# Splitting the softmax maxima after the transpose instead of before it, in a two-layer cross-attention kernel

### Which function is being tuned?

```python
scores = jnp.einsum('bhqd,bhkd->bhqk', q, k) * scale
scores = scores - scores.max(axis=-1, keepdims=True)
attn = jax.nn.softmax(scores, axis=-1)
y = jnp.einsum('bhqk,bhkd->bhqd', attn, v)
```

### Which lines change?

The negated maxima are written to `negm`, and ScalarE makes a second copy of them beside the first (`ms0`, `ms1`, the slots in which VectorE split them before). TensorE transposes the two whole copies at once, in the same 32x128 result. VectorE then reads the PSUM result twice: first it rounds it to float32r (`mhi`), then it computes `mhi * less_high + PSUM` into `mT`, where `less_high` is 0 for the 16 rows of the first copy and -1 for the 16 rows of the second. So the first 16 rows hold the rounded value and the last 16 the remainder. `less_high` is made once for each layer from the identity matrix. The split in SBUF (L583, L585) and its tile `mhl` are gone.

```diff
-        negm = sb("negm", [P, 2, MR // 2])
-        mhl = sb("mhl", [P, 2, 2, MR // 2], F32R)
+        negm = sb("negm", [P, 2, 2, MR // 2])
+        mhi = sb("mhi", [MR, P], F32R)
+        less_high = sb("less_high", [MR, 1])
...
-                            pe.wait_ge(sem["dve_m"], 4 * n + 2 * h + 2)
-                            pe.transpose(bank[f"mT{h}"][0:MR, 0, 0:P], mhl[:, h, :, :].bitcast(F32).rearrange("p c m -> p (c m)"),
+                            pe.wait_ge(sem["act_m"], 2 * n + h + 1)
+                            pe.transpose(bank[f"mT{h}"][0:MR, 0, 0:P], negm[:, h, :, :].rearrange("p c m -> p (c m)"),
...
+                        for n in due(f"ms{h}", i, k):
+                            act.wait_ge(sem["dve_s"], 16 * n + 8 * (h + 1))
+                            after(act, sem["pe_mT"], 2 * (n - 1) + h + 1)
+                            act.activation(negm[:, h, 1, :], negm[:, h, 0, :], ACT.Copy).then_inc(sem["act_m"], 1)
...
+            dve.tensor_reduce(less_high[:, :], ident[0:MR, MR // 2:MR], AX.X, ALU.add, negate=True).then_inc(sem["less"], 1)
...
                         if k % 8 == 0:
-                            after(dve, sem["dve_m"], 4 * (b - 1) + 2 * h + 2)
-                        dve.tensor_reduce(negm[:, h, :].rearrange("p (j t q) -> p j t q", j=HJ, t=KT)[:, j, :, qt], s_bank[k % 2][:, :, :],
+                            after(dve, sem["pe_mT"], 2 * (b - 1) + h + 1)
+                        dve.tensor_reduce(negm[:, h, 0, :].rearrange("p (j t q) -> p j t q", j=HJ, t=KT)[:, j, :, qt], s_bank[k % 2][:, :, :],
                                           AX.X, ALU.max, negate=True).then_inc(sem["dve_s"], 1)
                     for h in range(2):
-                        for n in due(f"ms{h}", i, k):
-                            dve.wait_ge(sem["dve_s"], 16 * n + 8 * (h + 1))
-                            after(dve, sem["pe_mT"], 2 * (n - 1) + h + 1)
-                            dve.tensor_copy(mhl[:, h, 0, :], negm[:, h, :]).then_inc(sem["dve_m"], 1)
-                            dve.wait_ge(sem["dve_m"], 4 * n + 2 * h + 1)
-                            dve.tensor_tensor(mhl[:, h, 1, :], negm[:, h, :], mhl[:, h, 0, :].bitcast(F32), ALU.subtract).then_inc(sem["dve_m"], 1)
                         for n in due(f"me{h}", i, k):
                             dve.wait_ge(sem["pe_mT"], 2 * n + h + 1)
                             after(dve, sem[f"m_load{h}"], 16 * n)
-                            dve.tensor_copy(mT[h][:, :], bank[f"mT{h}"][0:MR, 0, 0:P]).then_inc(sem["dve_mT"], 1)
+                            dve.tensor_copy(mhi[:, :], bank[f"mT{h}"][0:MR, 0, 0:P]).then_inc(sem["dve_mh"], 1)
+                            dve.wait_ge(sem["dve_mh"], 2 * n + h + 1)
+                            dve.scalar_tensor_tensor(out=mT[h][:, :], in0=mhi[:, :].bitcast(F32), scalar=less_high[:, 0:1],
+                                                     in1=bank[f"mT{h}"][0:MR, 0, 0:P], op0=ALU.mult, op1=ALU.add).then_inc(sem["dve_mT"], 1)
```

More of the change, by code:

```diff
@@ L169, in attention @@
         lo, hi = B * layer, B * (layer + 1)
-        sem = dict(sem, **core.sems(f"L{layer}", "b_load w_load wts rstd ones_set v_set bvx eo_set ones0 pe_bo bo"
+        sem = dict(sem, **core.sems(f"L{layer}", "b_load w_load wts less rstd ones_set v_set bvx eo_set ones0 pe_bo bo"
                                     + (" rot prod sum" if rope else " lora high_c pool_c")))
@@ L506, in step @@
                     for h in range(2):
+                        for n in due(f"ms{h}", i, k):
+                            act.wait_ge(sem["dve_s"], 16 * n + 8 * (h + 1))
+                            after(act, sem["pe_mT"], 2 * (n - 1) + h + 1)
+                            act.activation(negm[:, h, 1, :], negm[:, h, 0, :], ACT.Copy).then_inc(sem["act_m"], 1)
+                    for h in range(2):
                         for n in due(f"pe{h}", i, k):
@@ L542, in _ @@
             dve.memset(eo[:, :, :], 0.0).then_inc(sem["eo_set"], 1)
+            dve.tensor_reduce(less_high[:, :], ident[0:MR, MR // 2:MR], AX.X, ALU.add, negate=True).then_inc(sem["less"], 1)
+            dve.wait_ge(sem["less"], 1)
             dve.wait_ge(sem["rstd"], 1)
@@ L1235, in transformer @@
                         "pe_xT pe_q pe_k pe_v pe_s pe_t pe_pv pe_mT pe_o "
-                        "act_xT act_q act_k act_v act_p act_eo "
-                        "dve_xT dve_s dve_m dve_mT dve_rd dve_x dve_bn dve_st "
+                        "act_m act_xT act_q act_k act_v act_p act_eo "
+                        "dve_xT dve_s dve_mh dve_mT dve_rd dve_x dve_bn dve_st "
                         "pool_xn pool_y pool_yl pool_low high_kq high_y")
```

### Where does the old version spend its time?

How to read it: one execution, slowest core, us unless ns; L and a number is a source line. 1 busy time by engine, 2 the same in 40 slices (tenths; PEclk the granted TensorE clock), 3 DMA queues, 4 the chain that set the end, 5 groups by cost and what they waited for, 6 DMA issues and landing times. The chain is left out here.

```text
span 2085.6 us, 39506 instructions
## 1 busy us (share of the span) xinstructions
PE 1699.6 (81%) x13992; PEld 1295.0 (62%) x13992; DVE 1427.8 (68%) x2731; ACT 1204.1 (58%) x2061; POOL 830.5 (40%) x664
## 2 busy tenths in 40 slices
PE   0799999999999669668888888888889865984987
PEld 0567666776676358555666666666666544663887
DVE  5467777777777268536677777776777746675986
ACT  0166666666666369425555555555556545885875
POOL 0345444554453100154544455554555411221442
PEclk9789999999999679858888888888888877997999
DMA  6457666676666100255555565555556412456675
GB/s 188 93 134 154 151 152 149 158 155 158 145 145 133 29 15 0 70 102 117 127 124 128 127 130 123 121 119 132 120 122 137 102 39 101 204 221 282 227 258 201
DMA packets 152462, 281.25 MB, mean 135 GB/s; under 512 B 39888, under 2 KB 66128, under 8 KB 144080
## 3 DMA queue, kind: packets, MB, share of 16 engines
q1 hardware_dynamic: 152288, 278.96, 52.7%
HBM read 89.99 MB, written 59.77 MB: 72 GB/s over the span
## 5 line engine op out<-in xcount | busy, mean ns | idle before, releaser
L577 DVE TENSOR_REDUCE L_negm<-L_s_bank 128x2 f32<-128x512 f32 x1024 | 669.8, 684 | 408.0 <-PE L_s_bank L402 405.3
L505 ACT ACTIVATE L_prob<-L_t_bank 128x512 f32<-128x512 f32 x1024 | 572.3, 601 | 370.7 <-PE L_t_bank L418 361.7
L402 PE MATMUL L_s_bank<-L_kst,L_qst 48*128 48x256 f32 x2048 | 473.4, 342 | 121.2 <-DVE L_negm L577 111.3
L402 PEld LDWEIGHTS L_s_bank<-L_kst,L_qst 48*128 48x128 f32 x2048 | 321.9, 207 | 270.0 <-DVE L_negm L577 153.6
L418 PE MATMUL L_t_bank<-L_qst,L_kst 50*128 50x256 f32 x2048 | 461.6, 337 | 7.3 <-DMA L_qst<-L_mT 4.3
L418 PEld LDWEIGHTS L_t_bank<-L_qst,L_kst 50*128 50x128 f32 x2048 | 314.2, 205 | 23.5 <-ACT L_prob L505 11.2
L486 PE MATMUL L_eo<-L_prob,L_vext 128*17 128x256 f32 x4096 | 261.5, 392 | 5.4 <-ACT L_prob L505 5.3
L342 POOL TENSOR_TENSOR L_hl<-L_kq,L_hl 128x1024 fp32r<-128x1024 f32 x64 | 152.5, 2383 | 114.5 <-ACT L_hl L532 111.9
L296 POOL TENSOR_TENSOR L_kqr<-L_kqr,L_cs 128x1024 f32<-128x1024 f32 x32 | 75.6, 2362 | 268.6 <-DMA L_kqr<-L_kq 268.6
L1214 PE MATMUL G_acc<-G_w_out,G_hhl 128*128 128x256 f32 x1024 | 132.2, 288 | 45.5 <-DVE G_hhl L1183 45.3
L486 PEld LDWEIGHTS L_eo<-L_prob,L_vext 128*17 128x17 f32 x4096 | 105.5, 99 | 102.5 <-issue 9.7
(11 more groups left out here) (154 smaller groups left out, 2763.5 us busy)
## 6 DMA issues: line engine op xcount, KB each, us to landing
L_kst<-L_hl SPq DMA_DIRECT2D x384, 128.0 KB, 3.5
L_qst<-L_hl SPq DMA_DIRECT2D x384, 128.0 KB, 4.2
hidden_scratch<-G_hid SPq DMA_DIRECT2D x32, 1024.0 KB, 3.9
G_hid<-hidden_scratch SPq DMA_DIRECT2D x32, 1024.0 KB, 7.4
c_scratch<-L_cT SPq DMA_DIRECT2D x32, 512.0 KB, 3.1
L_rb<-r_scratch SPq DMA_DIRECT2D x64, 256.0 KB
L_cT<-c_scratch SPq DMA_DIRECT2D x32, 512.0 KB, 3.5
L_kqr<-L_kq SPq DMA_DIRECT2D x64, 256.0 KB, 4.6
```

The lines of the kernel that those rows point to most:

```text
L402: mm = pe.matmul(s_bank[k % 2][:, t, :], qst[n % 2][rows, j, t, P * qt:P * (qt + 1)], kst[n % 2][rows, j, t, :], start=True, stop=True)
L505: act.activation(prob[h][:, kt, j, :, :], t_bank[k % 2][:, :, :], ACT.Exp, scale=HD ** -0.5).then_inc(sem["act_p"], 1)
L577: dve.tensor_reduce(negm[:, h, :].rearrange("p (j t q) -> p j t q", j=HJ, t=KT)[:, j, :, qt], s_bank[k % 2][:, :, :], AX.X, ALU.max, negat ...
```

### How long did it take before?

| what | before |
|---|---|
| time, median of 3 (lowest to highest) | 2095.89 us (2089.61 to 2096.38) |
| profiled execution: time / span | 2087.36 us / 2085.6 us |
| busy: PE, DVE, ACT, POOL | 1699.6, 1427.8, 1204.1, 830.5 us |
| first attention layer, 100 to 755 us: granted TensorE clock | 0.92 |
| second attention layer, 955 to 1690 us: granted TensorE clock | 0.84 |
| TensorE idle before the score matmuls (L402), 200 to 600 us | 0.7 us |
| TensorE idle before the score matmuls (L402), 1100 to 1500 us | 58.4 us, all ended by VectorE's maxima (L577) |
| VectorE maxima (L577) in 200 to 600 us, and in 1100 to 1500 us | 343, and 257 (16 for each batch) |
| ScalarE idle before the exponentials (L505), ended by TensorE | 361.7 us |

### What happened to the run time?

Run time went down by 4.9%.

The changed kernel takes 1991.11 us (1986.1 to 1998.8) against 2096.07 us (2089.61 to 2096.38): ratio 0.9511, 95% interval 0.9486 to 0.9536, so about 105 us less (medians of four executions each). The profiled execution took 1991.47 us (span 1989.7); its span is 95.9 us shorter than that of the execution profiled before, which took 2087.36 us, less than any of the four behind the median.

The account below looks back on a forecast made before the run. TensorE sets the pace in the attention layers, held up by VectorE in the second. From 2095.9 us: 95 of waits and 40 of clock gained, about 15 lost to GpSimd's chain, net 120, giving 1976 us, range 1925 to 2045.

Parts of the forecast that it names:

- Its mechanism: Second attention layer: GpSimd's multiplications stretch VectorE's SBUF high and low parts to 2.16 and 2.26 us, delaying maxima and TensorE.
- TensorE's wait for the maxima, 95 of 111.3 us to come back: Over the span TensorE waits 111.3 us for maxima; removing VectorE's two SBUF operations was to return some 95 us.
- 40 us from TensorE's clock: Second layer's granted clock is 0.84 against 0.92 in the first; fewer stalls restore part of it, gaining 40 us.
- 15 us given back to GpSimd's chain: GpSimd's chain (DMA, three operations, ScalarE's high part, low part) comes nearer to the path, taking back about 15 us.
- The first layer, which had nothing to win: Between 200 and 600 us TensorE waits only 0.7 us for maxima, so the first attention layer gains nothing.
- The way to slower: 128 ScalarE copies each delay TensorE 0.9 us (115 us), only 50 of the stalls return: about 2160 us; slower 0.05.

### Why was the prediction right?

The prediction was 1976 us with a range of 1925 to 2045; 1991 us came out, 105 us less where 120 were forecast. Its mechanism held. Of the three terms of its sum the wait was over-counted by 17 us, the clock came out close, and the third came near its figure at a place where it was not expected.

- **The main cause.** In the second layer VectorE's copy and subtraction of 128x16 maxima in SBUF, 0.17 us each when undisturbed, were held up to 2.27 us by GpSimd's rotation (two multiplications and an addition of 2.35 us each). VectorE's next maximum came late, and so did the score bank, the part of PSUM that TensorE may fill with scores again only when their maxima are taken. Reading the transposed maxima from PSUM avoids it: those operations took 0.27 and 0.34 us in each of 128 executions, beside the same GpSimd work. Putting the SBUF pair back into the changed kernel, with nobody reading its result, made it 2101 us, against 2094.65 us for the kernel before; two SBUF reductions in its place gave 2013.5 us; the new split, but reading an SBUF copy, gave 2124 us; and with the rotation left out of both, the old and the new kernel took 1985.23 and 1980.05 us, 5 us apart instead of 105.
- **TensorE's wait for the maxima, 95 of 111.3 us to come back.** It fell to 33.6 us, so 78 came back, all of it in the second layer (103.7 to 25.7 us). What is left is many short waits (81, none over 0.7 us); by their length they fit the maxima of 0.68 us themselves, close behind the score matmuls, which was not tested. I had counted nearly all of the wait as caused by the held-up pair; without the rotation some 35 us of it stay in either kernel.
- **40 us from TensorE's clock.** TensorE's busy time in the second layer fell by 44 us, from 624.3 to 580.4, at a granted clock of 0.93 instead of 0.84. That fewer stalls bring the clock back held: with the SBUF pair put back, and the stalls with it, the clock of the layer was 0.84 again. The prediction gave no working for the 40, so that the size came out so close is in part luck.
- **15 us given back to GpSimd's chain** (the DMA, the rotation, and the high and low parts of k and q, which lead to the score matmuls). What TensorE's waits show in its place is another wait: 20.6 us (4.3 before) for the DMA that brings the maxima to the transposed scores, 16 us more. Leaving the rotation out of the changed kernel saves 11 us by the medians (1980.05 against 1991.11 us, from different rounds; 17 us by their ratios to the kernel before in the same rounds), but the wait for that DMA stays at 16.6 us. So the rotation costs about what the term said, but that wait is not its work: 16 us fitting into the sum where 15 stood is luck, and by which wait the chain costs its time these runs do not show. That the second layer still takes 21.2 us for a batch (302 maxima in 400 us) against 18.9 in the first (338) has some other reason, which these runs do not show.
- **The first layer, which had nothing to win.** It had nothing to win but lost 5.7 us, a term that the sum lacked. The loss is real, if small: the feed-forward layer behind it begins at 746.1 and 748.7 us in the two kernels with the old split, and at 751.8 to 756.5 us in the four that have the new split reading PSUM. ScalarE's copy (0.217 us) waits there for the last maximum, 4.3 us in a stretch of 400; whether that is the reason was not tried.
- **The sum, by the trace.** -78 (maxima) + 16 (DMA) - 44 (clock) gives -106 us for the second layer, against -101 between the two profiles (TensorE's other idle time in the layer grew by some 6 us); with +5.7 for the first layer the spans differ by 95.9. The 15 us by which the forecast missed are mostly the 17 us of waiting for maxima that did not come back.
- **The way to slower.** ScalarE, in order, was to delay the exponentials by 0.9 us at each of 128 copies, 115 us in all. Over all the copies it waited 15.6 us for VectorE, and its waits for TensorE before the exponentials fell from 361.7 to 255 us, so the copies had room in time that ScalarE spent waiting.

The Trainium skill, page "SBUF — State Buffer", section "Who interferes with whom", says that a VectorE instruction with two SBUF inputs, or a copy or cast in a mode that takes two ports, competes with GpSimd for one pair of ports, that the one that starts first keeps it for the whole instruction and the other blocks, and that with at most one SBUF input, outside those modes, VectorE does not compete. This case agrees: the subtraction of two SBUF inputs, begun 0.1 us behind a GpSimd multiplication of 2.34 us, took 2.27 us, and the fused operation with one SBUF and one PSUM tensor as inputs 0.333 to 0.338 us throughout. The same section says that `tensor_reduce` never competes on trn2, and the SBUF reductions of 0.16 and 0.17 us inside GpSimd's operations bear it out. The copy to float32r, with its one SBUF input, was held up too, for up to 2.18 us in the kernel before; whether it ran in a mode that takes two ports no run here shows.

### What carries over to other kernels?

Look at the mean of a small VectorE operation stage by stage, beside its least value: 0.17 us at least and 1.3 us on average, with single ones as long as GpSimd's operations, meant here that it was waiting, though the profile books the time as busy. Where the data pass through PSUM anyway, try the split or the subtraction where one operand is read from PSUM: it cost 0.34 us here and was never held up, while the same operations on a copy in SBUF were. And count the gain at the engine that waits in the end, with the clock that it gets back: here 78 us of waits and 44 us of busy time.

### What did the runs show that I had not expected?

- An operation that is held up and released at the end of one GpSimd operation frees VectorE just as the next one begins: with the SBUF pair put back, one copy took 0.85 us, and the subtraction behind it, 0.1 us into the next multiplication, all of 2.27 us. A pair of dependent SBUF operations can so pay twice.
- The split from an SBUF copy at the new place (2124 us) was slower than the kernel before (2094.65 us in the same rounds). Why is open; the hold-ups in the first layer (means of 591 and 519 ns, against 335 and 269 ns from PSUM) are one part that I had not counted.
- Two undisturbed reductions of 0.16 and 0.17 us for each half of a batch, 42 us of VectorE's time in all, cost about 22 us although VectorE was idle for a third of the span. Between the profiles with and without them (18.4 us of span apart) TensorE's busy time is 11.9 us longer (1677.3 against 1665.4) and its wait for the maxima 10.2 us longer (43.8 against 33.6), while its wait for the DMA of the maxima is shorter (9.1 against 20.6).
- In the kernel before, the copy was held up in the first layer too, where GpSimd does not rotate, and cost nothing that TensorE's waits show: it was idle for 0.7 us before the score matmuls of 200 to 600 us. What sets the second layer apart is the subtraction behind the copy, 175 ns on average in the first layer and 1286 in the second, where the copy rises only from 562 to 621 ns. One copy of the first layer, from 413.03 to 413.63 us, ended with GpSimd's 2.39 us subtraction for the low part of k and q (413.59); GpSimd began its next operation only at 421.75 us, so the subtraction behind the copy met nothing. The first layer, 200 to 600 us, and that copy:

```profile
L583 DVE CAST L_mhl<-L_negm 128x16 fp32r<-128x16 f32 x42 | 23.6, 562 | 1.4
...
L585 DVE TENSOR_TENSOR L_mhl<-L_negm,L_mhl 128x16 fp32r<-128x16 f32 x42 | 7.4, 175 | 1.4
```

```profile
413.03 0.60 DVE L583 CAST L_mhl<-L_negm 128x16 fp32r<-128x16 f32 x1
413.66 0.17 DVE L585 TENSOR_TENSOR L_mhl<-L_negm,L_mhl 128x16 fp32r<-128x16 f32 x1
```
